# A two-layer recurrent block on eight cores: each engine's order of work set out step by step, and the Gelu table fetched earlier

## The chip, the cores and the metric

The kernel runs on the 8 cores of one Trainium2 chip. Each core takes one of the 8 sequences and all the weights, and the cores don't exchange anything. The metric is the device time of the slowest core, in microseconds (us). The engines are called by their names in the profile: PE (TensorE), DVE (VectorE), ACT (ScalarE), POOL (GpSimd) and SP (SyncE, which issues most transfers).

## The reference

Each sequence has 512 tokens of width 128. Two layers are computed, each as x + s * silu(g):

```python
xn = _layernorm(x)
s = _L0_attn_ref(xn, ...)          # in-projection, 4-tap conv, gated scan with decay 0.9, out-projection
g = _silu(_L0_ffn_ref(xn, ...))    # softmax attention (16 heads of 8, over 128-wide x), layernorm,
                                   # 8 experts: relu(x @ w1[e]) @ w2[e], weighted by a two-level gate, layernorm
x = x + s * g
xn = _layernorm(x)
s = _L1_attn_ref(xn, ...)          # linear attention: relu(q), relu(k), vk = v^T k, out = vk q / norm, projection
g = _silu(_L1_ffn_ref(xn, ...))    # gate: softmax over 15, top 3 kept and renormalised
                                   # h = x @ fc1[e] + b; y += comb[e] * ((gelu(h_g) * h_x * mult) @ fc2[e] + b)
                                   # plus one shared expert of twice the width
x = x + s * g
```

## The kernel before, in words

The 512 tokens are two halves of 256 (`H = 2`, index h). All of softmax attention is cut into 8 items n: 4 groups of 4 heads for each half. For every item there are 8 score products for the maximum (`maxima`, L446, banks 0 and 1) and 8 transposed score products (`scores`, L464, banks 2 and 3), whose Exp on ScalarE writes `probs` (L764). `weighted` (L476) multiplies `probs` with the values into bank 4; ScalarE copies the result to `oT` (L893), TensorE transposes it (L419), and VectorE divides it into `o_n` (L974, L977).

When a half's last item is done its *post* chain follows (`post_at`): transpose of `o_n`, projection with `w_o0` (L513), residual and statistics on VectorE, the inverse square root on GpSimd, `z1`, transpose of `z1`, `x1T` on ScalarE, gate logits (L523), the two-level gate in small VectorE operations with two small Exp on ScalarE (L800, L803), the combine weights `comb`, their transpose (L529) and the bias product (L535).

The 8 experts of layer 0 for each half (`moe0`) are an up group (`expert_up`, L553: two products of 256 columns), the relu `hz` on ScalarE (`expert`, L814), a down group (`expert_down`, L566: four products of 128 columns, shown as eight in the trace) and `add_expert` on VectorE into `acc0` (L1051). Up groups write banks 5, 2 and 3, down groups banks 0 and 1 in turn: `expert_down` waits until the sum before the last has been read.

After a half's eighth expert its *tail* follows (`tail_at`): statistics, `zt`, `zg`, Tanh on ScalarE, product with `s_tok`, new `x_all`, statistics, `xn1`, its transpose, `xT1` and its split into a high and a low part, logits of layer 1 (L587), their Exp for half 0 (L824; for half 1 GpSimd raises e to a power), and then `gate1_at`: the top 3 of 15 into `comb1`, its transpose (L595) and the bias product (L601). Linear attention (`lin_at`, `lin_end_at`: q L608, k and v L612, vk L621, num L629, transposes of `l_on`, projection L640) is laid beside it.

Layer 1's 15 experts and the shared one are 17 *units* for each half (`UNITS`). A unit k has six products of 256 columns (`unit_up`, L663 to L665, banks 2 to 4 in a ring of 3), a Gelu on ScalarE (`gel`, L855), `a1` on VectorE (L1179), a second product (`unit_down`, L678, banks 0 and 1) and its sum into `acc1` on VectorE (L1197). `unit_down` of unit k waits until the sums up to k - 2 are made. The weights `fc1` are split into high and low parts by ScalarE casts (L900, L904) and VectorE subtractions (L1258), which lie between the experts. `fin_at` closes a half: `z1`, a Tanh, `fw`, `x_all`, and the transfer out.

What sets the order: every engine runs one loop over steps s (`for s in range(END)`), and in each step it issues what is due by tables of numbers. Before, most tables hold one number for a whole thing, and the engines follow it by fixed offsets: expert e of half h has the step `MOE0[h][e]` for the up group on TensorE and hz on ScalarE, and 3 steps later (`DOWN0`) for the down group and `add_expert`. `post_step` and `tail_step` turn a step into a place in the post or tail chain, by `POST_SLOTS` or `TAIL_SLOTS` steps for each place. An engine does its work strictly in the order of issue, so a wait of one instruction holds all that stands behind it. The trace shows one ACT_TABLE_LOAD at the start and one ahead of the first Gelu.

Of the kernel before, what the change touches and what calls it, by code (L numbers as in the profile page):

```python
# [18 lines left out]
P = 128  # L19
# [7 lines left out]
NG = NH // 4  # L27
# [14 lines left out]

EARLY = 4
WARM = [8, 1, 1]
ATT_END = ITEMS * NI + LAG + 6
MOE0 = [[ATT_END + o for o in (-14, -12, -10, -5, -2, 0, 3, 6)],  # L50
        [ATT_END + o for o in (11, 13, 16, 17, 19, 20, 22, 25)]]
# [10 lines left out]
POST_AT = {"onT": 0, "on_sb": 1, "proj": 2, "r1": 2, "rstd1": 4, "z": 5, "turn2": 6, "x1": 7, "logits": 8, "group": 9,
           "gexp": 10, "expert": 11, "eexp": 12, "comb": 13, "cturn": 17, "cT": 18, "bias": 19}
POST_SLOTS = [1.5, 1.0]
POST0 = [ITEMS * (NG - 1) + OUTPUT + 3, ITEMS * (NI - 1) + OUTPUT + 3]
TAIL_AT = {"stats2": 0, "z2": 2, "gain": 3, "tanh": 4, "w": 5, "ws": 6, "stats3": 7, "xn1": 9, "turn4": 10, "xT1": 10,
           "logits1": 12, "lsub": 11, "lexp": 14}
GATE1_AT = {"lsum": 12, "score": 15, "top8": 17, "rep": 18, "mask": 18, "tsum": 19, "comb": 21, "cturn1": 23, "cT1": 23,
            "bias1": 27}
SPLIT1 = [ATT_END - 8 + 2 * i for i in range(1 + (E1 + 1) // 2)]  # L70
TAIL_SLOTS = [1.0, 1.5]
DOWN0 = 3
TAIL0 = [MOE0[0][-1] + 4, MOE0[1][-1] + 4]
GATE1 = [TAIL0[0] - 1, TAIL0[1] + 14]
RING, DOWN, ADD = 3, 5, 6
BIAS1 = 10
LIN_AT = {"q": 12, "kv": 15}
LIN_END = TAIL0[1] + 26
LIN2_AT = {"vk": 0, "vk_sb": 0, "num": 3, "on": 3, "oT": 6, "oT_sb": 7, "pr": 9, "s1": 10}
FIN_AT = {"tanh": 0, "gate": 1}  # L80
FIN0 = [FFN1[0] + 2 * UNITS + 5, FFN1[1] + 2 * UNITS + 6]

# [65 lines left out]
def build(nc, d, out):  # L148
    with ExitStack() as ctx:
# [105 lines left out]
        fw = sb("fw", [P, TH, P])  # L255

# [82 lines left out]

        def post_step(h, s):  # L340

            steps = [p for p in range(30) if POST0[h] + int(p * POST_SLOTS[h]) == s]
            return steps[0] if steps else None

        def tail_step(h, s):

            steps = [p for p in range(30) if TAIL0[h] + int(p * TAIL_SLOTS[h]) == s]
            return steps[0] if steps else None
# [25 lines left out]
        def before_bias(h):  # L374

            return sum(MOE0[h][e] + DOWN0 < POST0[h] + int((POST_AT["bias"] + 1) * POST_SLOTS[h]) for e in range(E0))

# [37 lines left out]
        def _(pe):  # L415
# [64 lines left out]
            def ssm_at(s):  # L480
                for i in range(2):
# [6 lines left out]
                    if s == AT[f"z{i}"] + SECOND:  # L488
# [81 lines left out]
            def moe0(s):  # L570
                if moe0_at(s):
                    expert_up(*moe0_at(s))
# [929 lines left out]
```

## Time and profile before

| | |
|---|---|
| runs shown | 195.55, 196.05, 209.3 us; median 196.05 |
| profiled execution | 195.7 us |
| its span, slowest core | 193.9 us; the cores 190.6 to 193.9 |
| PE busy | 173.7 us (90%) |
| PEld (weight loads) busy | 126.4 us (65%) |
| DVE busy | 136.8 us (71%) |
| ACT busy | 97.2 us (50%) |
| POOL busy | 66.2 us (34%) |
| transfers | 8.42 MB, nearly all in the first seventh of the span |

The span is from the first to the last instruction of a core. Busy times overlap; the share of one engine is over the whole span. A wait in brackets behind a row of the timeline is the idle time of that engine ahead of it, with the instruction that released it. "PEclk" is the TensorE clock granted, as a share of 2.4 GHz. Of a PE row the recorded time runs on past the moment at which the next row begins.

### The profile page before, as it was taken

To read this page: it belongs to the slowest core of one execution; us is meant where nothing else is said; L and a number is where in the kernel's file an instruction comes from. 1 tells how busy PE (TensorE), PEld (TensorE's weight loads), DVE (VectorE), ACT (ScalarE), POOL (GpSimd) and SP (SyncE) were. 2 spreads that over 40 slices of the span, in tenths; PEclk is the share of its full clock that TensorE was granted. 3 is DMA by queue.
4 is the path that set the end of the run, shared out by engine and by line. 5 is a ranking of instruction groups with operands and counts; after the bars stand their busy time and mean duration, and the time that the engine had idled before them with its cause. 6 is when DMAs were issued, how large, how long until landed. Compare 5 with 4: busy or idle time off the path is not lost.

```text
span 193.9 us, 3440 instructions; the slowest of 8 cores (190.6 to 193.9 us)
## 1 busy us (share of the span) xinstructions
PE 173.7 (90%) x1120; PEld 126.4 (65%) x1120; DVE 136.8 (71%) x398; ACT 97.2 (50%) x203; POOL 66.2 (34%) x85
## 2 busy tenths in 40 slices
PE   7998987989898989997997978999898999899980
PEld 6652343535454555554774967899787999799970
DVE  2226889786676778865134588865789879988884
ACT  2164447764556545667866554544632442434320
POOL 5300469999575763544000051110021360000000
PEclk9999669999999999999999699999999999999997
DMA  5999970000000000000000000000000000000000
GB/s 95 271 357 286 365 265 0 3 2 3 0 0 3 0 0 3 0 0 0 3 2 0 3 2 0 0 0 3 0 0 5 0 0 3 0 27 5 2 0 27
DMA packets 4175, 8.42 MB, mean 43 GB/s; under 512 B 807, under 2 KB 3006, under 8 KB 3774
## 3 DMA queue, kind: packets, MB, share of 16 engines
q1 hardware_dynamic: 3598, 7.75, 12.6%
q10 hardware_dynamic: 560, 0.46, 1.1%
q8 instruction: 9, 0.15, 0.3%
q14 instruction: 8, 0.07, 0.1%
HBM read 7.94 MB, written 0.26 MB: 42 GB/s over the span
## 4 chain that ended last, share of the span: by engine, by line
PE 77%; DVE 9%; issue 5%; ACT 5%; POOL 2%; POOLq 0%; ACTq 0%; DVEq 0%
PE bank L464 8%; PE bank L476 8%; PE bank L678 7%; PE bank L446 7%; PE bank L566 7%; PE bank L553 6%; PE bank L429 4%; PE bank L419 4%; PE bank L424 4%; PE bank L663 4%; PE bank L665 4%; PE bank L664 4%; DVE nm L945 2%; POOL uc L1341 1%; DVE acc L1197 1%
## 5 line engine op out<-in xcount | busy, mean ns | idle before, releaser
L945 DVE TENSOR_REDUCE nm<-bank 128x1 f32<-128x512 f32 x64 | 42.7, 686 | 16.6 <-PE bank L446 16.5
L764 ACT ACTIVATE probs<-bank 128x512 f32<-128x512 f32 x64 | 37.1, 599 | 25.9 <-PE bank L464 25.7
L464 PE MATMUL bank<-qx,ks 128*128 128x512 f32 x64 | 32.3, 510 | 1.2 <-ACT probs L764 0.8
L855 ACT ACTIVATE gel<-bank,vec 128x256 f32<-128x256 f32 x34 | 16.0, 474 | 28.1 <-PE bank L665 27.3
L446 PE MATMUL bank<-ks,qm 128*128 128x512 f32 x56 | 25.1, 455 | 1.3 <-DVE nm L945 1.2
L678 PE MATMUL bank<-fc,a 128*128 128x128 f32 x120 | 18.9, 280 | 1.6 <-DVE acc L1197 1.4
L1280 POOL TENSOR_SCALAR rstd<-mv 128x2 f32<-128x2 f32 x8 | 1.8, 226 | 53.4 <-DVE mv L927 53.4
L1327 POOL TENSOR_TENSOR qx<-qs,vec 128x512 fp32r<-128x512 f32 x16 | 17.2, 1093 | 8.3 <-DVE qs L952 8.3
L464 PEld LDWEIGHTS bank<-qx,ks 128*128 128x128 f32 x64 | 12.0, 188 | 11.4 <-issue 9.7
L566 PE MATMUL bank<-w,hz 128*128 128x128 f32 x128 | 18.0, 286 | 1.2 <-ACT hz L814 1.2
L1179 DVE SCALAR_TENSOR_TENSOR a<-bank,vec,gel 128x256 f32<-128x256 f32 x34 | 16.3, 480 | 3.9 <-issue 2.1
L566 PEld LDWEIGHTS bank<-w,hz 128*128 128x128 f32 x128 | 17.2, 200 | 2.6 <-ACT hz L814 2.0
L1197 DVE SCALAR_TENSOR_TENSOR acc<-bank,comb,acc 128x128 f32<-128x128 f32 x60 | 18.0, 343 | 0.3 <-PE bank L678 0.2
L814 ACT ACTIVATE hz<-bank,vec 128x256 f32<-128x256 f32 x32 | 13.3, 470 | 9.3 <-PE bank L553 6.0
L678 PEld LDWEIGHTS bank<-fc,a 128*128 128x128 f32 x120 | 15.9, 191 | 2.6 <-issue 1.6
L553 PE MATMUL bank<-x1T,w 128*128 128x256 f32 x64 | 17.3, 397 | 0.0
L1303 POOL TENSOR_TENSOR qm<-qs,vec 128x1024 fp32r<-128x1024 f32 x7 | 13.3, 1897 | 11.6 <-DVE qs L939 11.6
L476 PE MATMUL bank<-probs,v_aug 128*32 128x256 f32 x256 | 17.1, 385 | 0.0
L446 PEld LDWEIGHTS bank<-ks,qm 128*128 128x128 f32 x56 | 11.1, 199 | 8.7 <-DVE nm L945 4.3
L1051 DVE SCALAR_TENSOR_TENSOR acc<-bank,comb,acc 128x128 f32<-128x128 f32 x32 | 9.7, 344 | 10.0 <-PE bank L566 9.8
L553 PEld LDWEIGHTS bank<-x1T,w 128*128 128x128 f32 x64 | 11.6, 196 | 1.4
L476 PEld LDWEIGHTS bank<-probs,v_aug 128*32 128x32 f32 x256 | 6.6, 109 | 7.8 <-issue 3.5
(208 smaller groups left out, 330.8 us busy)
## 6 DMA issues: line engine op xcount, KB each, us to landing
w<-in_w SPq DMA_DIRECT2D x2, 1024.0 KB, 9.7
fc<-in_fc SPq DMA_DIRECT2D x1, 1920.0 KB, 15.3
fc<-in_fc SPq DMA_DIRECT2D x1, 960.0 KB, 17.7
rows<-in_rows SPq DMA_DIRECT2D x1, 512.0 KB
w_k<-in_w_k SPq DMA_DIRECT2D x1, 256.0 KB, 4.5
w_q<-in_w_q ACTq DMA_DIRECT2D x1, 256.0 KB, 6.6
w_dt<-in_w_dt SPq DMA_DIRECT2D x1, 256.0 KB, 5.6
sfc<-in_sfc SPq DMA_DIRECT2D x1, 256.0 KB, 9.9
```

What stands on the lines that cost most here:

```text
L446: pe.matmul(ps_m[i % 2][:], q, k, start=True, stop=True).then_inc(s_made, 1)
L464: pe.matmul(ps_t[j % 2][:], ks[:, g, kt * P:(kt + 1) * P], qx[:, n % 2, 2 * rp:2 * rp + 2, :], start=True, stop=True).then_inc(t_made, 1)
L476: mm = pe.matmul(ps_o[32 * r:32 * r + 32, 0:SH], v_aug[:, kt, 4 * g + r, :], probs[:, 2 * kt + r // 2, r % 2 * SH:(r % 2 + 1) * SH], start ...
L553: mm = pe.matmul(ps_z(k)[:, SH * c:SH * (c + 1)], w1[:, e, c * P:(c + 1) * P], x1T[:, h, :], start=True, stop=True)
L566: mm = pe.matmul(ps_y[k % 2][:, t * P:(t + 1) * P], hz[:, k % 2, c, t * P:(t + 1) * P], w2[:, e, c, :], start=(c == 0), stop=(c == 1))
L678: mm = pe.matmul(ps_y[k % 2][:, t * P:(t + 1) * P], a1[:, k % RING, t * P:(t + 1) * P], w, start=True, stop=True)
L764: a.activation(probs[:, j % ITEMS, :], ps_t[j % 2][:], ACT.Exp, scale=SCALE).then_inc(exp_done, 1)
L855: a.activation(gel[:, k % RING, :], ps_g[k % RING][:, 0:SH], ACT.Gelu, bias=bias).then_inc(gelu_done, 1)
L945: v.tensor_reduce(nm[:, n % 2, t, r:r + 1], ps_m[i % 2][:], AX, ALU.max, negate=True).then_inc(s_read, 1)
L1179: v.scalar_tensor_tensor(out=a1[:, k % RING, :], in0=ps_g[k % RING][:, SH:S], scalar=bias, in1=gel[:, k % RING, :], op0=ALU.add, op1=ALU.m ...
L1197: ins = v.scalar_tensor_tensor(out=sums, in0=ps_y[k % 2][:, t * P:(t + 1) * P], scalar=1.0 if u < 2 else comb1[:, TH * h + t, u - 2:u - 1] ...
L1327: p.tensor_tensor(qx[:, n % 2, 2 * rp:2 * rp + 2, :], q, one.unsqueeze(2).broadcast_to([P, 2, SH]), ALU.mult).then_inc(qx_made, 1)
```

## The change

Every thing that an engine does gets a step of its own in a table, for each half, expert and item. The loop over steps, the instructions, their data and their semaphores remain. Nothing is computed in another way. Of the expert tables, the one that all four engines followed is now four (the weights' splitting likewise has one for ScalarE and one for VectorE):

```diff
-MOE0 = [[ATT_END + o for o in (-14, -12, -10, -5, -2, 0, 3, 6)],
-        [ATT_END + o for o in (11, 13, 16, 17, 19, 20, 22, 25)]]
+UP = [[71, 73, 76, 88, 89, 105, 107, 112],
+      [123, 126, 134, 136, 137, 145, 154, 169]]
+HIDDEN = [[71, 73, 92, 96, 102, 103, 106, 116],
 ...
             def moe0(s):
-                if moe0_at(s):
-                    expert_up(*moe0_at(s))
-                if moe0_at(s - DOWN0):
-                    expert_down(*moe0_at(s - DOWN0))
+                if moe0_at(UP, s):
+                    expert_up(*moe0_at(UP, s))
+                if moe0_at(DOWN, s):
+                    expert_down(*moe0_at(DOWN, s))
```

Two activations are added on ScalarE, both of one column into a new tile `idle`, and a wait in the q product that holds at once there:

```diff
+        idle = sb("idle", [P, 1])
 ...
             def lin_at(h, s):
                 if s == LIN_AT[h]["q"]:
                     pe.wait_ge(gb.read, gb.start(f"lq_{h}"))
+                    pe.wait_ge(ga.read, ga.full(f"turn4_{h}"))
 ...
                     a.activation(lg[:, 1, :, 0:E1], lg[:, 0, :, 0:E1], ACT.Exp).then_inc(gate1[h].sem, 1)
+                    a.activation(idle[:], idle[:], ACT.Gelu)
 ...
                 a.copy(up[:, i, 3:3 + S], ps_t[i][:]).then_inc(u_read, 1)
+            a.activation(idle[:], vec[:, 0:1], ACT.Identity)
             act.wait_ge(v_made, 1)
```

GpSimd's and SyncE's instructions and their order are unchanged. TensorE's order is the same up to its last eight `scores` products. What follows shows three places, and two more in words. Lines behind the change are some 7 to 10 higher in number: L553 becomes L560, L566 L573, L419 L426, L814 L822, L893 L903.

**TensorE, from the last attention item's oT transpose to the transpose of z1 of half 1.** L553 are up groups and L566 down groups, L513 is the projection. Before, from the oT transpose on:

```order
L419 MATMUL bank7<-ident,oT 128x128 x2
L553 MATMUL bank2<-x1T,w1 128x256 x2
L566 MATMUL bank1<-w2,hz 128x128 x4
L419 MATMUL bank6<-ident,o_n 128x128 x2
L553 MATMUL bank3<-x1T,w1 128x256 x2
L513 MATMUL bank6<-w_o0,o_nT 128x128 x2
L566 MATMUL bank0<-w2,hz 128x128 x4
L553 MATMUL bank2<-x1T,w1 128x256 x2
L566 MATMUL bank1<-w2,hz 128x128 x4
L419 MATMUL bank6<-ident,z1 128x128 x2
```

Now, from the row behind the oT transpose on:

```order
L560 MATMUL bank2<-x1T,w1 128x256 x2
L573 MATMUL bank0<-w2,hz 128x128 x4
L426 MATMUL bank6<-ident,o_n 128x128 x2
L573 MATMUL bank1<-w2,hz 128x128 x4
L520 MATMUL bank6<-w_o0,o_nT 128x128 x2
L560 MATMUL bank3<-x1T,w1 128x256 x2
L560 MATMUL bank2<-x1T,w1 128x256 x2
L573 MATMUL bank0<-w2,hz 128x128 x4
L573 MATMUL bank1<-w2,hz 128x128 x4
L560 MATMUL bank3<-x1T,w1 128x256 x2
L573 MATMUL bank0<-w2,hz 128x128 x4
L426 MATMUL bank6<-ident,z1 128x128 x2
```

Two up groups and one down group more stand between the projection (w_o0) and the transpose of z1; the oT transpose itself has one down group fewer ahead of it.

**ScalarE, the end of attention.** probs are the last Exp, stack_a and qs the casts of weights, hz the relu of an expert (bank5 twice are experts 2 and 3 of half 0). Before:

```order
L764 ACTIVATE probs<-bank2 128x512
L900 CAST stack_a<-sfc1 128x512
L764 ACTIVATE probs<-bank3 128x512
L806 COPY cT<-bank6 8x256
L904 CAST qs<-fc1 128x512
L814 ACTIVATE hz<-bank5,vec 128x256 x2
L893 COPY oT<-bank4 128x256
L904 CAST qs<-fc1 128x512 x2
L814 ACTIVATE hz<-bank2,vec 128x256 x2
```

Now:

```order
L772 ACTIVATE probs<-bank2 128x512
L910 CAST stack_a<-sfc1 128x512
L772 ACTIVATE probs<-bank3 128x512
L914 CAST qs<-fc1 128x512
L814 COPY cT<-bank6 8x256
L822 ACTIVATE hz<-bank5,vec 128x256 x2
L903 COPY oT<-bank4 128x256
L914 CAST qs<-fc1 128x512
L822 ACTIVATE hz<-bank5,vec 128x256 x2
```

The oT copy stood behind the hz of expert 3, and stands behind that of expert 2 now.

**TensorE, from the end of unit 2 to the transpose of comb1 of half 0.** L663 to L665 (now L671 to L673) are units' first products, L678 (L686) their second ones. Before:

```order
L663 MATMUL bank4<-xT1_hi,qs 128x256
L664 MATMUL bank4<-xT1_lo,qs 128x256
L665 MATMUL bank4<-xT1_hi,qm 128x256
L595 MATMUL bank7<-ident,comb1 15x128 x2
L678 MATMUL bank0<-sfc2,a1 128x128 x2
```

Now, from two rows later in unit 2:

```order
L672 MATMUL bank4<-xT1_lo,qs 128x256
L673 MATMUL bank4<-xT1_hi,qm 128x256
L620 MATMUL bank6<-w_qkv1,xT1 128x256 x2
L686 MATMUL bank0<-sfc2,a1 128x128 x2
L671 MATMUL bank2<-xT1_hi,qs 128x256
L672 MATMUL bank2<-xT1_lo,qs 128x256
L673 MATMUL bank2<-xT1_hi,qm 128x256
L671 MATMUL bank2<-xT1_hi,qs 128x256
L672 MATMUL bank2<-xT1_lo,qs 128x256
L673 MATMUL bank2<-xT1_hi,qm 128x256
L686 MATMUL bank1<-sfc2,a1 128x128 x2
L602 MATMUL bank7<-ident,comb1 15x128 x2
```

The k and v product (w_qkv1), the second products of units 0 and 1 and the six of unit 3 now stand ahead of the comb1 transpose, which was next behind unit 2.

Two more places in words. ScalarE's table load stood directly ahead of the first Gelu, behind the copies lk and lv of half 0. Now it stands directly behind the small Exp of layer 1's gate, followed by the one-column Gelu, the hz of the last expert and the Gelus of units 0 to 3; the copies lk and lv come later. And on VectorE half 0's tail and half 1's layer-0 gate are interleaved: the statistics of acc0 stood ahead of the gate's last five operations (those that make comb), and zt and the two zg behind them, followed by the `add_expert` of expert 0 of half 1. Now the statistics stand behind the gate's first three operations, and zt and zg ahead of its last five, and two further tail operations (on tht and zt) behind them, all ahead of that `add_expert`.

## Rows read from the trace of the kernel before

**Rows 1.** Cores view: span and mean granted TensorE clock, of two cores

```profile
core 0: 193.9 us, clock 0.968
...
core 3: 193.7 us, clock 0.976
```

**Rows 2.** Windows, core 0: stretch, length, busy us (PE, PEld, DVE, ACT, POOL), PEclk

```profile
90.00:105.00 15.00, 14.14 (x118) 9.27 (x110) 5.33 (x21) 10.25 (x23) 0.35 (x1) 1.00 0.01 2
105.00:110.00 5.00, 4.12 (x17) 3.76 (x18) 2.22 (x6) 2.71 (x8) 0.00 (x0) 0.66 0.01 3
110.00:140.00 30.00, 27.14 (x186) 24.51 (x184) 22.59 (x92) 17.09 (x42) 5.21 (x8) 1.00 0.00 1
140.00:155.00 15.00, 13.23 (x103) 12.38 (x104) 13.47 (x51) 5.15 (x13) 3.60 (x5) 1.00 0.01 2
155.00:170.00 15.00, 14.42 (x120) 13.87 (x119) 13.36 (x55) 6.08 (x15) 3.42 (x1) 1.00 0.01 1
170.00:189.60 19.60, 18.91 (x155) 18.08 (x153) 16.85 (x53) 6.66 (x14) 0.00 (x0) 1.00 0.03 8
```

**Rows 3.** Windows view of core 3, one stretch, columns as above

```profile
105.00:110.00 5.00, 3.81 (x23) 3.21 (x23) 2.35 (x7) 3.19 (x8) 0.00 (x0) 1.00 0.02 3
```

**Rows 4.** Timeline, TensorE of core 3: start, us, line, tiles, [idle before]

```profile
107.34 0.44 PE L419 MATMUL bank<-ident,oT 128*128 128x128 f32 x2 [1.19 <-ACT oT L893]
```

**Rows 5.** Timeline, TensorE of core 0, 91 to 167 us, columns as above

```profile
91.71 0.47 PE L464 MATMUL bank<-qx,ks 128*128 128x512 f32 x1 [0.54 <-ACT probs L764]
...
105.88 0.44 PE L419 MATMUL bank<-ident,oT 128*128 128x128 f32 x2 [1.19 <-ACT oT L893]
...
107.79 1.92 PE L566 MATMUL bank<-w,hz 128*128 128x128 f32 x8
...
110.65 0.61 PE L513 MATMUL bank<-w_o,o_nT 128*128 128x128 f32 x4
...
115.13 0.44 PE L419 MATMUL bank<-ident,z 128*128 128x128 f32 x2 [1.22 <-DVE z L932]
115.40 1.03 PE L553 MATMUL bank<-x1T,w 128*128 128x256 f32 x4
116.27 1.05 PE L566 MATMUL bank<-w,hz 128*128 128x128 f32 x8
117.16 0.51 PE L523 MATMUL bank<-w_gate,x1T 128*128 128x12 f32 x4
...
121.56 1.16 PE L566 MATMUL bank<-w,hz 128*128 128x128 f32 x8 [1.17 <-ACT hz L814]
...
140.82 0.39 PE L595 MATMUL bank<-ident,comb 128*15 128x128 f32 x2 [1.19 <-DVE comb L1142]
...
149.06 0.68 PE L678 MATMUL bank<-fc,a 128*128 128x128 f32 x4 [0.94 <-DVE acc L1197]
...
166.11 0.41 PE L419 MATMUL bank<-ident,l_on 128*128 128x128 f32 x2 [0.47 <-ACT l_oT L847]
```

**Rows 6.** Timeline, VectorE of core 0

```profile
114.47 0.60 DVE L932 TENSOR_SCALAR z<-r,mv,rstd 128x128 f32<-128x128 f32 x2
```

**Rows 7.** Timeline, ScalarE of core 0, 104 to 181 us

```profile
104.72 0.84 ACT L814 ACTIVATE hz<-bank,vec 128x256 f32<-128x256 f32 x2 [1.68 <-PE bank L553]
105.45 0.37 ACT L893 COPY oT<-bank 128x256 f32<-128x256 f32 x1
...
120.57 0.21 ACT L803 ACTIVATE g<-g 128x8 f32<-128x8 f32 x1 [1.71 <-DVE g L1020]
...
137.46 1.28 ACT L855 ACT_TABLE_LOAD   x1
138.75 1.38 ACT L855 ACTIVATE gel<-bank,vec 128x256 f32<-128x256 f32 x3
...
178.85 0.48 ACT L855 ACTIVATE gel<-bank,vec 128x256 f32<-128x256 f32 x1 [0.69 <-PE bank L665]
180.02 0.48 ACT L855 ACTIVATE gel<-bank,vec 128x256 f32<-128x256 f32 x1 [0.69 <-PE bank L665]
```

More of the change, by code:

```diff
@@ L62 @@
[L62 to L75, printed above, removed]
-BIAS1 = 10
[L77 to L81, printed above, removed]
+UNITS = 17
+SHIFT = [10, 18, 26, 34, 42, 50, 58, 66]
@@ new lines @@
+POST_AT = [{"onT": 53, "on_sb": 54, "proj": 56, "r1": 56, "z": 60, "turn2": 62, "x1": 63, "logits": 65, "group": 66,
+            "gexp": 68, "expert": 69, "eexp": 72, "comb": 77, "cturn": 78, "cT": 83, "bias": 86, "bias_add": 87},
+           {"onT": 91, "on_sb": 102, "proj": 102, "r1": 102, "z": 110, "turn2": 118, "x1": 120, "logits": 122,
+            "group": 125, "gexp": 128, "expert": 128, "eexp": 128, "comb": 132, "cturn": 143, "cT": 147, "bias": 149,
+            "bias_add": 153}]
+UP = [[71, 73, 76, 88, 89, 105, 107, 112],
+      [123, 126, 134, 136, 137, 145, 154, 169]]
@@ new lines @@
+GATE1_AT = [{"lsum": 157, "score": 162, "top8": 162, "rep": 163, "mask": 165, "tsum": 167, "comb": 171,
+             "cturn1": 181, "cT1": 181, "bias1": 184, "bias1_sb": 195},
+            {"lsum": 205, "score": 205, "top8": 207, "rep": 211, "mask": 212, "tsum": 213, "comb": 215,
+             "cturn1": 225, "cT1": 226, "bias1": 227, "bias1_sb": 227}]
+LIN_AT = [{"q": 155, "q_sb": 161, "kv": 178, "kv_sb": 185},
+          {"q": 193, "q_sb": 193, "kv": 195, "kv_sb": 195}]
+LIN2_AT = [{"vk": 198, "vk_sb": 199, "num": 200, "on": 200, "oT": 205, "oT_sb": 205, "pr": 208, "s1": 208},
+           {"vk": 217, "vk_sb": 196, "num": 203, "on": 204, "oT": 207, "oT_sb": 208, "pr": 211, "s1": 224}]
@@ L84 @@
+FFN1 = [173, 206]
+RING = 3
+UNIT_DOWN = 5
+UNIT_ADD = 6
+BIAS1 = 10
+FIN_AT = [{"tanh": 218, "gate": 224},
+          {"tanh": 250, "gate": 254}]
+END = 256
 class Uses:
@@ L338, in ffn1_at @@
             return None
[L340 to L348, printed above, removed]
         def fc1_pair(i):
@@ L374, in before_bias @@
         def before_bias(h):
-            return sum(MOE0[h][e] + DOWN0 < POST0[h] + int((POST_AT["bias"] + 1) * POST_SLOTS[h]) for e in range(E0))
+            return sum(SUM[h][e] < POST_AT[h]["bias_add"] for e in range(E0))
         def ps_z(k):
@@ L530, in post_at @@
                     mm.then_inc(gb.made, 1)
-                if p == POST_AT["bias"]:
+                if s == POST_AT[h]["bias"]:
                     pe.wait_ge(gb.read, gb.start(f"bias_{h}"))
```

290 lines of the change are left out of this document (151 added, 139 removed), and 6 rows, old and new, of tables (AT, TAIL_AT).

## The prediction

> **What bounds the kernel now.** Four views were read in this order. First the cores: core 0 is the slowest with 193.9 us, and core 3 reaches 193.7 at a higher mean clock [rows 1]. The profiled execution took 195.7 us, so 1.8 us lie around the span; the median of the three runs shown is 196.05, 0.35 above it. Then the windows of core 0 from 90 us on, where the order first changes: TensorE is busy in 73.05 of 80 us up to 170 [rows 2], and idle for only 6.95. It is the bound, and an order can give back little but its waits. Then the timeline of TensorE, which puts names to the waits: 6.72 of the 6.95 us are seven places [rows 5]. I call them **G** (a score product waits 0.54 for an exponential), **A** (the last oT transpose, 1.19), **B** (the transpose of z1, 1.22), **C** (an expert's second product waits for hz, 1.17), **D** (the transpose of comb1, 1.19), **E** (a unit's second product waits for the sums in acc1, 0.94) and **F** (the last l_on transpose, 0.47). Last the timeline of ScalarE, for what stands ahead of the releasers.
>
> Two things correct the idle column. A group's recorded time runs past the start of the next: an up group is recorded at 1.03 and the next starts 0.87 behind it, a down group at 1.05 and the next 0.89 behind [rows 5]. So a wait is about 0.16 longer than its idle says. And the clock: on core 0 the granted clock is 0.66 in the stretch 105 to 110, a mixture of 1.2 and 2.4 GHz, against 1.00 before and after [rows 2]; the down group there is recorded at 1.92 [rows 5]. Core 3 has 1.00 in that stretch with the same 1.19 us wait [rows 3, 4]. From the last oT transpose to the end core 0 takes 193.9 - 105.88 = 88.0 us and core 3 193.7 - 107.34 = 86.4 [rows 1, 4, 5]. The slow stretch costs 1.6 us, on some cores only, and core 3 is as late without it. So the sum is made on core 3, since the slowest core counts.
>
> **The change, part by part.** TensorE's rows are alike up to the last eight score products, and GpSimd's whole order is unchanged: nothing is to be gained before 91 us. No arithmetic is removed, so TensorE's busy work stays.
>
> *Last attention item (G, A).* An up group (0.87) now stands where G's wait was, but the score products still alternate with exponentials, so I leave 0.3 of 0.70 as waits spread over them: gain 0.4. At A, ScalarE used to take the oT copy behind the hz of the fourth expert: that hz waited until 104.72, and the copy came at 105.45, ending TensorE's wait at 105.88 [rows 7, 5]. Now the copy stands ahead of that hz, directly behind the hz of the third expert. It needs only the last weighted products, and between those and the transpose TensorE has the bias product and an up group, at least 0.87, against 0.43 from the copy's start to the transpose. Gain 1.35, the whole. If the preceding hz pair is late by its own 0.84, 0.4 of this stays.
>
> *The z1 transpose (B).* From the projection to the transpose 4.48 us pass (110.65 to 115.13), a chain over VectorE and GpSimd whose last part is the normalisation at 114.47 [rows 5, 6]. The new order puts three up and three down groups between the two: 3 x 0.87 + 3 x 0.89 = 5.28. That covers 4.48: gain 1.38. Without the cover, nothing.
>
> *The gate of half 1 (C).* From the logits (117.16) to the waiting down group (121.56) are 4.40 us [rows 5]; before, the work between covered 4.40 - 1.33 = 3.07. Now three up groups and one down group stand there, 3.50, and the logits' own 0.44 (3.07 less two up and one down): 3.94. The two small exponentials (120.57 is the second) still stand ahead of the hz that is waited for [rows 7], so 0.5 stays. New on VectorE: half 0's statistics, zt and zg now stand between the parts of this gate, ahead of add_expert of the next expert; behind that wait are the comb operations, and the down group after next needs the sum. I charge 0.4, an estimate from the three 0.5 us operations that moved ahead of it less the slack of one down group. C gives 1.33 - 0.9 = 0.4. Bounds: 1.33 if VectorE keeps up, and -0.8 if all three operations reach TensorE.
>
> *The Gelu table (part of D).* The load took 1.28 us, from 137.46, and the first Gelu followed at 138.75 [rows 7]; a1 of the first unit, and comb1 behind it in VectorE's order, waited on that. Now it lies behind the one Exp of the tail, with a Gelu of one column behind it. It is followed by the hz of the last expert, which waits for its up group anyway: from the last small Exp to that hz TensorE has the rest of the q product, a down and an up group, 1.76 us and more, against 1.28 and the 0.2 of a tiny activation. Cost 0; if hz is nevertheless held, 0.5 at most. The rows show no time between the load's end and the Gelu behind it. The Trainium skill, *ScalarE: Activation LUTs*, section "What ACT_TABLE_LOAD costs", puts a drain of about 1.38 us beside the 1.28; by it the sum would be about 1.1 us worse. This case's trace does not agree: 137.46 + 1.28 is 138.74, and the Gelu starts at 138.75. The early Identity on one column falls into ScalarE's wait for the v product: 0.
>
> *comb1 (D).* The transpose now stands behind the k and v product and behind the second down group of the units. Between unit 2 and it are that product, a full unit and another down group; a unit's pace is 1.17 (178.85 to 180.02) [rows 7], so the cover is over 1.17 against a wait of 1.35. With a1 no longer held by the load, I take the whole 1.35; bound from below 0.2.
>
> *Unit sums (E).* VectorE is 13.47 us busy in the 15 from 140 [rows 2], and all of half 1's tail is still laid between the units there. I see nothing that shortens it: gain 0, with bounds -1.1 and +1.1.
>
> *l_on (F).* A further group of six unit matmuls stands ahead of the transpose, more than the 0.63 waited: gain 0.6. comb1 and bias1 of half 1, the closing products of half 0 and their VectorE operations move some units later; TensorE is 18.91 busy in the 19.6 us from 170 [rows 2], with VectorE at 16.85, so they find room: cost 0, bound 1.
>
> Sum: 0.4 + 1.35 + 1.38 + 0.4 + 1.35 + 0 + 0.6 = 5.5. Core 3: 193.7 - 5.5 = 188.2. Core 0: 193.9 - 5.5 - 1.6 = 186.8, if its slow stretch goes too. The slowest counts: 188.2 + 1.8 = 190.0, 3% under 196.05.
>
> **The rivals.** *R1, everything opens:* the earlier start of both tails also gives VectorE room at C and E, gain 5.5 + 0.9 + 1.1 = 7.5, time 188.0. For it: half 0's tail now starts earlier against the experts. Against: the busy VectorE from 140.
>
> *R2, VectorE becomes the bound:* waits removed at B and D return as waits for the sums, since the same VectorE work must now be done in less time: 2.7 back, time 192.7. For it: 13.47 of 15 busy. Against: from 110 to 140 it is busy in only 22.59 of 30 [rows 2].
>
> *R3, the clock:* the waits sit elsewhere, and one of the eight cores keeps a stretch at 1.2 GHz behind the last oT transpose or another place: 1.6 more, time 191.6. For it: cores with the same wait differ in it.
>
> *R4, a load that holds ScalarE longer:* behind the small Exp it holds the engine as long again as it is recorded, 1.28 more; less 0.28 of slack (1.76 - 1.28 - 0.2) the last expert's products come 1.0 late: 191.0. It decides if a gap opens behind the load, which the row at 138.75 speaks against. This is the mechanism that the Trainium skill's *ScalarE: Activation LUTs* describes as a drain.
>
> *R5, slower:* the units are paced by VectorE in the second half too. From 140.82 to 149.06, where it carries a tail beside them, TensorE got through five units in 8.24 us, 1.65 each with its waits and the gate's products in it [rows 5]. If all 17 units of half 1, which now carry half 1's moved gate and half 0's close, ran so, 17 x (1.65 - 1.17) = 8.2 us come on top: 198.2, slower than before. It passes 195.7 where these units take over 1.50 us each; over 2% slower needs 1.76.
>
> *R6, no effect:* the moved waits reappear one for one: 195.7.
>
> **How the numbers follow.** Chances: the forecast 0.50, R1 0.18, R2 0.16, R3 0.06, R4 0.05, R5 0.03, R6 0.02. Each case of its own is good for about 1 us either way. The range goes from 187.2 (R1 less 0.8) to 193.2 (R2 and half a microsecond); outside are R5, R6 and edges of R1 and R2, under 2 in 10. About 2% is what a measurement of this kernel can tell from no change; faster by over 2% is below 192.1. The forecast, R1, R3, R4 nearly whole and a quarter of R2 lie there: 0.81. Within 2%: 0.17. Slower: 0.02.
>
> **What would show each step.** A: the last oT transpose starts about 1.4 us earlier than 105.88 on a core that came to 91 us at the same time, without a wait, and the clock stays at 1.00 there. B: no wait at the z1 transpose. C: a wait for hz of about half a microsecond, and one for acc0. Table: one load between the last small Exp and an hz, none before the first Gelu. D: no wait at the comb1 transpose. E: waits for acc1 as long as before. The prediction is wrong if waits for VectorE (acc0, acc1, a1) grow by over 1 us in sum, if a core shows a slow stretch after 91, or if E vanishes.

## The result, and the profile after

The changed kernel took 186.81 and 187.16 us where the kernel before took 194.96 to 196.05: a ratio of 0.956, with a 95% interval from 0.950 to 0.963, so 4.4% faster. (Executions in which the cores of one die ran disturbed are left out of every comparison and median.) The profiled execution took 186.81 us, 1.8 of them around its span of 185.0. The forecast was 190.0, with a range from 187.2 to 193.2: the direction was right, the gain was forecast 3.2 us too small, and both times lie just under the range. Of the seven places six opened about as forecast, or more; the seventh, E, opened against the forecast.

The cores view of the kernel after, the slowest core and one other:

```profile
core 0: 184.3 us, clock 0.976
...
core 2: 185.0 us, clock 0.974
```

The windows of its slowest core, core 2 (columns as in [rows 2]):

```profile
90.00:105.00 15.00, 15.00 (x125) 10.26 (x114) 5.94 (x23) 12.30 (x29) 0.51 (x1) 1.00 0.01 2
105.00:110.00 5.00, 5.00 (x40) 4.79 (x39) 4.74 (x15) 3.53 (x9) 0.66 (x2) 1.00 0.02 3
110.00:140.00 30.00, 29.67 (x210) 26.65 (x209) 25.98 (x108) 16.65 (x42) 5.27 (x9) 1.00 0.00 1
140.00:155.00 15.00, 15.00 (x125) 14.74 (x125) 13.40 (x48) 5.81 (x14) 6.04 (x3) 1.00 0.01 2
155.00:170.00 15.00, 15.00 (x131) 14.92 (x129) 14.03 (x55) 6.67 (x16) 0.00 (x0) 1.00 0.01 3
```

From 90 to 170 us TensorE is idle for 0.33 us, against 6.95 in [rows 2], and the granted clock is 1.00 in every stretch; the stretch at 0.66 has no counterpart on any of the eight cores up to 180 us. (When TensorE has done its last product the clock goes to 0.50 in both kernels, where it costs nothing: from 183 to 185 here, from 192 to 194 on core 0 before.) VectorE is as busy from 140 to 155 as before (13.40 against 13.47).

The timeline of TensorE, core 2, at the places of [rows 5]; what stands in brackets is the idle time ahead and its releaser:

```profile
88.67 0.44 PE L426 MATMUL bank<-ident,oT 128*128 128x128 f32 x2 [0.50 <-ACT oT L903]
...
103.39 0.38 PE L426 MATMUL bank<-ident,oT 128*128 128x128 f32 x2
...
112.19 0.38 PE L426 MATMUL bank<-ident,z 128*128 128x128 f32 x2
...
118.05 1.16 PE L573 MATMUL bank<-w,hz 128*128 128x128 f32 x8 [0.23 <-ACT hz L822]
...
129.28 2.25 PE L573 MATMUL bank<-w,hz 128*128 128x128 f32 x16
131.29 0.36 PE L671 MATMUL bank<-xT_hi,stack_a 128*128 128x256 f32 x1
...
133.50 1.03 PE L620 MATMUL bank<-w_qkv,xT 128*128 128x256 f32 x4
...
135.97 0.38 PE L602 MATMUL bank<-ident,comb 128*15 128x128 f32 x2
...
141.31 0.68 PE L686 MATMUL bank<-fc,a 128*128 128x128 f32 x4
142.54 0.38 PE L426 MATMUL bank<-ident,xn 128*128 128x128 f32 x2
...
157.01 0.38 PE L426 MATMUL bank<-ident,l_on 128*128 128x128 f32 x2
...
179.79 0.68 PE L686 MATMUL bank<-fc,a 128*128 128x128 f32 x4 [0.46 <-DVE acc L1207]
```

No brackets are left at A (103.39), B (112.19), D (135.97), E (141.31) and F (157.01), nor at a score product behind 88.67 (G). C keeps 0.23. The last bracket, in front of the last product of all, was there before too (0.48 on core 0). One second product ahead of it, at 178.64, waits 0.16.

The oT transpose of the sixth attention item (88.67 here) is the last place ahead of the first difference, so it is a good zero. On core 3 of the kernel before it stood here:

```profile
89.97 0.44 PE L419 MATMUL bank<-ident,oT 128*128 128x128 f32 x2 [0.50 <-ACT oT L893]
```

From there to the end of the span core 3 took 193.7 - 89.97 = 103.7 us; after, core 2 takes 185.0 - 88.67 = 96.3 and core 0 96.2. This **closing stretch** repeats between the cores of one kernel within 0.3 us as long as no slow clock falls into it (a clock below 1.00 while TensorE still works), and it is what the experiments are read by. The whole difference is 7.4 us in the closing stretch, 1.3 because the core reached it earlier (88.67 against 89.97), and 0.2 because the slowest core before was core 0 with 193.9 and not core 3: 8.9 us, 195.7 to 186.8. About 1.8 us lie around the span in both.

### The profile page after: what moved, and what is told of

Same layout as the page of the kernel before. It is cut to its first block, busy times and chain, and to the rows that moved or that the text cites. A ratio compares the mean times of both kernels' runs of the same rounds, so it can differ in the third digit from the quotient of the medians.

```text
span 185.0 us, 3444 instructions; the slowest of 8 cores (184.1 to 185.0 us)
## 1 busy us (share of the span) xinstructions
PE 170.3 (92%) x1120; PEld 123.3 (67%) x1120; DVE 136.3 (74%) x398; ACT 97.4 (53%) x205; POOL 65.9 (36%) x85
## 4 chain that ended last, share of the span: by engine, by line
PE 77%; DVE 6%; POOL 4%; issue 4%; DMA 4%; ACT 2%; ACTq 1%; POOLq 0%; DVEq 0%
PE bank L471 8%; PE bank L686 8%; PE bank L483 8%; PE bank L573 8%; PE bank L560 7%; PE bank L453 6%; PE bank L671 4%; PE bank L436 4%; PE bank L673 4%; PE bank L672 4%; DMA w_q<-in_w_q 4%; PE bank L426 3%; POOL uc L1351 2%; DVE nm L955 1%; POOL qx L1337 1%
## 5 line engine op out<-in xcount | busy, mean ns | idle before, releaser
L453 PE MATMUL bank<-ks,qm 128*128 128x512 f32 x56 | 24.5, 441 | 1.4 <-DVE nm L955 1.3
L686 PE MATMUL bank<-fc,a 128*128 128x128 f32 x120 | 18.8, 279 | 0.6 <-DVE acc L1207 0.6
L1207 DVE SCALAR_TENSOR_TENSOR acc<-bank,comb,acc 128x128 f32<-128x128 f32 x60 | 18.1, 342 | 0.3 <-PE bank L686 0.2
L573 PE MATMUL bank<-w,hz 128*128 128x128 f32 x128 | 17.4, 280 | 0.3 <-ACT hz L822 0.2
L822 ACT ACTIVATE hz<-bank,vec 128x256 f32<-128x256 f32 x32 | 13.4, 469 | 8.1 <-PE bank L560 5.4
L573 PEld LDWEIGHTS bank<-w,hz 128*128 128x128 f32 x128 | 15.8, 191 | 2.6 <-ACT hz L822 1.8
L686 PEld LDWEIGHTS bank<-fc,a 128*128 128x128 f32 x120 | 15.9, 190 | 1.4 <-DVE a L1189 0.6
L560 PE MATMUL bank<-x1T,w 128*128 128x256 f32 x64 | 16.1, 382 | 0.0
L560 PEld LDWEIGHTS bank<-x1T,w 128*128 128x128 f32 x64 | 11.4, 190 | 1.3
L765 ACT ACTIVATE stack_a<-bank,vec 128x512 fp32r<-128x512 f32 x8 | 6.2, 776 | 10.1 <-PE bank L436 10.0
```

The costliest lines, as they stand in the source:

```text
L453: pe.matmul(ps_m[i % 2][:], q, k, start=True, stop=True).then_inc(s_made, 1)
L560: mm = pe.matmul(ps_z(k)[:, SH * c:SH * (c + 1)], w1[:, e, c * P:(c + 1) * P], x1T[:, h, :], start=True, stop=True)
L573: mm = pe.matmul(ps_y[k % 2][:, t * P:(t + 1) * P], hz[:, k % 2, c, t * P:(t + 1) * P], w2[:, e, c, :], start=(c == 0), stop=(c == 1))
L686: mm = pe.matmul(ps_y[k % 2][:, t * P:(t + 1) * P], a1[:, k % RING, t * P:(t + 1) * P], w, start=True, stop=True)
L1207: ins = v.scalar_tensor_tensor(out=sums, in0=ps_y[k % 2][:, t * P:(t + 1) * P], scalar=1.0 if u < 2 else comb1[:, TH * h + t, u - 2:u - 1] ...
```

## The experiments

Each kernel was timed in five rounds. "Closing stretch" is read on cores without a slow clock unless the text says otherwise; after has 96.2 to 96.4, before 103.6 to 103.8. "Put back" means the kernel after with that one thing as it was before; of its code the changed table rows are shown.

### The table alone

The kernel before with this line (and the tile `idle` with the Identity that fills it), all orders untouched:

```
     a.activation(lg[:, 1, :, 0:E1], lg[:, 0, :, 0:E1], ACT.Exp).then_inc(gate1[h].sem, 1)
+    a.activation(idle[:], idle[:], ACT.Gelu)
```

> The kernel before with only the Gelu on one column behind the small Exp of the tail (and the Identity that fills its column); every order as before. Theory L, the load was what VectorE and the comb1 transpose (D) waited on, as the prediction's part on the table says: a1 of unit 0 comes up to 1.2 us earlier, D shrinks by about as much, the time falls by 1.0 to 1.3 us, to 194.4 to 194.7. Theory V, VectorE reached that a1 only 0.19 us before it could start (idle of 0.19 ahead of 139.33), because the sum of the last expert ahead of it had itself waited for TensorE: then D shrinks by 0.2, the wait for the sums (E) stays, and the time falls by 0.2, to 195.5. A ScalarE that is held longer by the load would show as a later hz of the last expert: up to 1 us slower.

Ratio to before 1.000 (0.998 to 1.002), 195.3 us. The timeline of VectorE, core 0, and behind it TensorE's comb1 transpose:

```profile
137.99 0.61 DVE L1054 SCALAR_TENSOR_TENSOR acc<-bank,comb,acc 128x128 f32<-128x128 f32 x2 [0.60 <-PE bank L567]
138.51 0.18 DVE L1140 TENSOR_REDUCE gm<-lg 128x2 f32<-128x30 f32 x1
138.72 0.17 DVE L1141 TENSOR_SCALAR gm<-gm 128x2 f32<-128x2 f32 x1
138.81 0.48 DVE L1182 SCALAR_TENSOR_TENSOR a<-bank,vec,gel 128x256 f32<-128x256 f32 x1
```

```profile
140.29 0.39 PE L596 MATMUL bank<-ident,comb 128*15 128x128 f32 x2 [0.92 <-DVE comb L1145]
```

The first Gelu came 1.4 us earlier (at 137.10, which is 48.84 us behind the sixth oT transpose; before 138.75, 50.25 behind it), but a1 gained little: it now follows without a gap, and the gap had been 0.19. D shrank by 0.27 of its 1.19, and at E 0.96 is waited, as before. The closing stretch is 103.3 to 103.5, some 0.3 shorter. What VectorE waited for was the last expert's product (0.60 ahead of 137.99, as before). Theory V holds.

### The order alone

The kernel after without that one line.

> The kernel after without the Gelu on one column, so that the table is loaded again ahead of the first unit's Gelu; all orders as after. Theory L: the first Gelu comes 1.0 to 1.3 us later than 132.27, a1 of unit 0 with it, and behind the cover of the k and v product 0.4 to 1.0 us reach TensorE: 187.2 to 187.8. Theory V: ScalarE is idle between the last hz (about 130.3) and that Gelu, the load starts there without waiting for the unit's product, and nothing moves: 186.8, within 0.2.

187.2 us, ratio 0.958 (0.955 to 0.961), closing stretch 96.2 to 96.3. The timeline of ScalarE, core 2:

```profile
130.04 0.84 ACT L822 ACTIVATE hz<-bank,vec 128x256 f32<-128x256 f32 x2 [1.61 <-PE bank L560]
130.90 1.28 ACT L863 ACT_TABLE_LOAD   x1
132.84 0.47 ACT L863 ACTIVATE gel<-bank,vec 128x256 f32<-128x256 f32 x1 [0.66 <-PE bank L673]
```

The load runs right behind the last hz, ends at 132.18, and the Gelu waits 0.66 more for TensorE's product. With or without the early fetch the time is the same in the new order, and in the old one within what can be told: the whole change is the order.

### A put back

```
-OUTPUT = [26, 34, 42, 50, 58, 66, 72, 95]
+OUTPUT = [26, 34, 42, 50, 58, 66, 72, 97]
```

> The kernel after with the last oT copy on ScalarE behind the hz of the fourth expert, as before; nothing else. By the theory of A: that hz waits for its up group, ends at about 104.3, the copy takes 0.37 more, and the transpose starts at about 104.7 instead of 103.39: a recorded wait of 1.1 to 1.2 us, the time 1.3 us longer, 188.1 to 188.4. Rival (slack behind it takes it up, since the o_n transpose and the projection have work ahead of them): 187.0 to 187.4. Rival (the wait also costs a stretch at a granted clock below 1.00 on some core, as on core 0 before): such a stretch right behind it, 189.8.

189.2 us, ratio 0.969 (0.966 to 0.972). TensorE of core 3, and the windows of that core:

```profile
104.01 0.64 PE L426 MATMUL bank<-ident,oT 128*128 128x128 f32 x2 [1.19 <-ACT oT L903]
```

```profile
100.00:105.00 5.00, 3.81 (x30) 2.52 (x29) 1.49 (x5) 3.78 (x11) 0.00 (x0) 0.91 0.00 0
105.00:110.00 5.00, 5.00 (x30) 4.65 (x29) 3.79 (x10) 1.62 (x4) 0.00 (x0) 0.75 0.01 3
```

The wait is back with exactly its old length. On core 0, at full clock, the closing stretch is 97.6, so it costs 1.4, the 1.35 of the forecast. On cores 3 and 5 the clock falls behind it and the stretch is 99.3, 1.7 more. The slowest core counts, so A with its clock is worth more than its own wait: the time is some 2.2 us above the 187.0 of after, and the rival that counted on the clock came true.

### B put back

```
-           {"onT": 91, "on_sb": 102, "proj": 102, "r1": 102, "z": 110, "turn2": 118, "x1": 120, "logits": 122,
+           {"onT": 91, "on_sb": 102, "proj": 102, "r1": 102, "z": 110, "turn2": 109, "x1": 120, "logits": 122,
```

> The kernel after with the z1 transpose of half 1 earlier on TensorE, behind two up groups and one down group as it stood before instead of three and three; nothing else. By the theory of B: z is ready 4.8 us behind the projection (106.47 to 111.27), the work between covers 3.1, so a recorded wait of about 1.5 us and 1.7 lost there; the gate of half 1 then starts about 1 us sooner against the experts, so the 0.23 wait for hz (C) goes: 188.0 to 188.4. Rival (the chain over VectorE and GpSimd shortens when TensorE stops sending it sums): a wait under 0.8, 187.2 to 187.5.

189.5 us, ratio 0.971 (0.967 to 0.975), closing stretch 98.2 to 98.5, so 2.1 longer. The transpose stands behind two up groups and one down group, 2.63 us of work; the kernel before had one up group and two down groups there, 2.65. TensorE, core 7:

```profile
111.78 0.44 PE L426 MATMUL bank<-ident,z 128*128 128x128 f32 x2 [1.63 <-DVE z L942]
...
113.82 2.25 PE L573 MATMUL bank<-w,hz 128*128 128x128 f32 x16
```

The wait is 1.63 + 0.16, and 0.3 more lies in the pair of down groups recorded at 2.25 (two take 0.89 + 1.05 = 1.94), where the second waits for its hz. C kept its 0.23: only the transpose was moved, the logits kept their place, so the expectation that the gate would start sooner was mistaken. The chain from projection to z is 4.8 us long, and three up and three down groups (5.28) cover it.

### D: the cover on TensorE put back

```
-LIN_AT = [{"q": 155, "q_sb": 161, "kv": 178, "kv_sb": 185},
+LIN_AT = [{"q": 155, "q_sb": 161, "kv": 171, "kv_sb": 185},
-             "cturn1": 181, "cT1": 181, "bias1": 184, "bias1_sb": 195},
+             "cturn1": 178, "cT1": 181, "bias1": 184, "bias1_sb": 195},
```

> The kernel after with the k and v product ahead of unit 0 and the comb1 transpose right behind unit 2's first product, both as before; nothing else. The prediction's theory of D (the cover on TensorE, that product and the second down group, is what opened it): a wait of 0.3 to 1.2 us at the comb1 transpose, 187.3 to 188.1. Theory V (comb1 itself comes earlier, because the last expert's product stands ahead of unit 0 and VectorE takes comb1 ahead of a1; it was done at 133.3 and wanted at 136.0): no wait at all, 186.8, within 0.2.

187.8 us, ratio 0.961 (0.958 to 0.964), closing stretch 96.7 to 96.9. TensorE, core 7:

```profile
133.39 0.38 PE L602 MATMUL bank<-ident,comb 128*15 128x128 f32 x2
...
136.38 0.68 PE L686 MATMUL bank<-fc,a 128*128 128x128 f32 x4 [0.22 <-DVE acc L1207]
...
141.13 0.68 PE L686 MATMUL bank<-fc,a 128*128 128x128 f32 x4 [0.20 <-DVE acc L1207]
```

There is no wait at the transpose, although what the prediction called its cover is gone. Theory V holds on this point: in the new order D does not need the cover. But 0.5 us are lost all the same, which theory V did not expect, at the units' second products: TensorE, less delayed, runs into VectorE's sums. So the k and v product between the units is cover for E.

### E: the last expert's product put back

```
-        [131, 135, 142, 148, 153, 160, 172, 173]]
+        [131, 135, 142, 148, 153, 160, 172, 174]]
```

> The kernel after with the second product of the last expert behind unit 0's first product, as it stood before, instead of ahead of it; nothing else. Theory E1 (the wait for acc1 is gone because VectorE gets the last expert's product 0.7 us earlier against the units): the last expert's sum and all that VectorE does behind it come 0.68 later (one unit's first product less what VectorE waited); the sum of unit 3 was done 0.2 us before TensorE wanted it at 141.31, so a wait of about 0.5 us is back there, 187.3. Theory E2 (it is gone because VectorE's own order lost the copy of bias1 and the two gate operations there): no wait there, 186.8.

187.9 us, ratio 0.961 (0.958 to 0.964), closing stretch 97.0 to 97.2. TensorE, core 1:

```profile
130.93 0.36 PE L671 MATMUL bank<-xT_hi,stack_a 128*128 128x256 f32 x1 [0.24 <-ACT hz L822]
...
142.50 0.68 PE L686 MATMUL bank<-fc,a 128*128 128x128 f32 x4 [0.20 <-DVE acc L1207]
```

The wait for acc1 is back, with 0.20 instead of the 0.5 of theory E1, since unit 0's first product now waits 0.24 for the last hz and so brings TensorE there later. The "no wait" of theory E2 did not come. E1 holds with this second wait added: 0.20 and 0.24, each 0.16 longer than its bracket, make up the 0.8 us that this place is worth. VectorE's own order has its share too, as the next run shows.

### E: VectorE's order put back

```
-GATE1_AT = [{"lsum": 157, "score": 162, "top8": 162, "rep": 163, "mask": 165, "tsum": 167, "comb": 171,
-             "cturn1": 181, "cT1": 181, "bias1": 184, "bias1_sb": 195},
+GATE1_AT = [{"lsum": 157, "score": 162, "top8": 162, "rep": 163, "mask": 165, "tsum": 174, "comb": 176,
+             "cturn1": 181, "cT1": 181, "bias1": 184, "bias1_sb": 183},
-           {"stats2": 170, "z2": 177, "gain": 179, "tanh": 180, "w": 181, "ws": 182, "stats3": 184, "xn1": 187,
+           {"stats2": 175, "z2": 178, "gain": 179, "tanh": 180, "w": 182, "ws": 184, "stats3": 185, "xn1": 188,
```

> The kernel after with VectorE's order at the start of the units as before: the copy of bias1 ahead of the sum of unit 2, the last gate sum behind the last expert's sum, statistics and comb1 of the tail behind a1 of unit 0, and the tail of half 1 laid out as before. TensorE and ScalarE as after. Theory O (VectorE's order is the larger part of what closed E): the copy is 0.34 of work more ahead of the sum of unit 3, the normalisation waits for GpSimd's rstd again (0.5), together 0.8 less the 0.2 of margin: a wait of 0.4 to 0.8 for acc1, 187.4 to 187.8. Theory P (the place of the last expert's product on TensorE is the larger part): a wait under 0.2, 186.8 to 187.1.

189.1 us, ratio 0.967 (0.965 to 0.968), closing stretch 98.1, so 1.8 longer. TensorE and VectorE, core 1:

```profile
137.21 0.68 PE L686 MATMUL bank<-fc,a 128*128 128x128 f32 x4 [0.44 <-DVE acc L1207]
...
142.72 0.68 PE L686 MATMUL bank<-fc,a 128*128 128x128 f32 x4 [0.95 <-DVE acc L1207]
```

```profile
132.53 0.48 DVE L1189 SCALAR_TENSOR_TENSOR a<-bank,vec,gel 128x256 f32<-128x256 f32 x1 [0.39 <-ACT gel L864]
...
134.88 0.60 DVE L942 TENSOR_SCALAR zt<-acc,mv,rstd 128x128 f32<-128x128 f32 x2 [0.52 <-POOL rstd L1292]
...
139.28 0.42 DVE L1155 COPY bias<-bank 128x256 f32<-128x256 f32 x1 [0.38 <-PE bank L608]
```

The wait of E is back whole (0.95), with a second one ahead of it. Theory O holds, and more than it said. VectorE is the engine that sets the pace here, and it stood still for three others: 0.39 for a Gelu, 0.52 for GpSimd's rstd, 0.38 for TensorE's bias product, and then spent 0.34 on the copy. That makes 1.63 of the 1.8 us. (In the kernel before itself the Gelu held it for 0.19 and the bias product not at all; its rows are shown further down.) In the order of after, the same stretch of VectorE has statistics and comb1 where it waited for the Gelu, two a1 where it waited for rstd, and the copy only six units later.

### Both edits of E together

> Both edits together: VectorE's order at the start of the units as before, and the last expert's second product behind unit 0's first product as before. If these two things hold the whole of E, the wait for acc1 is back at 0.8 to 1.0 us (0.94 before), the time 188.0 to 188.6. If a third thing held it (TensorE reaches the place later than before for the k and v product that is now between the units), the wait stays at or under 0.5, 187.5.

189.5 us, ratio 0.971 (0.969 to 0.972), closing stretch 98.4 to 98.6: waits for acc1 of 0.70 and 0.97 on core 6. The time is above what was expected, and the effects don't add (1.8 and 0.8 give 2.2); that both let VectorE come late for the same product is the likely reason.

### VectorE's whole order put back

With VectorE's order of before kept to the very end, the engines wait for one another in a circle and such a kernel never ends, so there is no time for it. Here VectorE runs in the order of before only up to the end of half 1's tail, the other engines in that of after:

```
 def _(dve):
+    globals().update(TABLES_DVE)   # the slots of before for VectorE's steps
```

> TensorE's and ScalarE's orders and the early table as after; VectorE's order as before up to the end of half 1's tail (the close of half 0 and the gate of half 1 stay as after). Theory T (the covered waits are TensorE's and ScalarE's doing; VectorE's own order matters where its sums are waited for): no wait at the last oT transpose, at most half a microsecond at the transposes of z1 and comb1, a wait for acc1 of 0.5 to 1.2 us at the units' second products, about 1 us around the gate of half 1: 188.3 to 189.5. Rival V2 (VectorE's order carries much of the whole, since half 0's tail now comes earlier on it): waits of over 3 us in sum between 115 and 135 us, 190 or more. Rival V3 (its order matters nowhere): 187.0.

199.0 us, ratio 1.020 (1.016 to 1.023): about 2% slower than before. TensorE, core 5:

```profile
108.55 0.44 PE L616 MATMUL bank<-ident,o_n 128*128 128x128 f32 x2 [2.61 <-DVE o_n L1180]
...
126.63 1.13 PE L750 MATMUL bank<-x1T,w 128*128 128x256 f32 x4 [1.66 <-ACT hz L1013]
...
133.13 0.69 PE L616 MATMUL bank<-ident,xn 128*128 128x128 f32 x2 [1.86 <-DVE xn L1135]
```

Even on core 7, the only one whose clock stays at 1.00 there, the closing stretch is 105.4, 1.7 longer than before's. Rival V2 holds (3.76 us of waits from 115 to 135 us): VectorE's order has to follow the others'. In the first of these waits its o_n stands behind sums and splits that now come later; in the second a Tanh on ScalarE waits for VectorE's zg, with the hz that TensorE needs behind it.

### C taken away, and where it went

```
-            "group": 125, "gexp": 128, "expert": 128, "eexp": 128, "comb": 132, "cturn": 143, "cT": 147, "bias": 149,
+            "group": 125, "gexp": 128, "expert": 128, "eexp": 129, "comb": 132, "cturn": 143, "cT": 147, "bias": 149,
-          [120, 133, 141, 144, 146, 151, 158, 164]]
+          [120, 128, 141, 144, 146, 151, 158, 164]]
```

> The kernel after with the hz of the second expert of half 1 ahead of the second small exponential of its gate on ScalarE (it could start at 115.9, ScalarE is idle for 1.22 us there); nothing else. By the theory of C (the hz that TensorE waits for stands behind an exponential that waits for VectorE): the 0.23 wait is gone, 0.39 gained: 186.4 where after is 186.8. Rival (the second exponential comes later for it and the gate with it, or the next product waits for its sum): 186.8.

187.0 us, ratio 0.957 (0.956 to 0.958), closing stretch 96.2: no gain. TensorE, core 0:

```profile
118.89 2.28 PE L560 MATMUL bank<-x1T,w 128*128 128x256 f32 x8
121.19 1.13 PE L573 MATMUL bank<-w,hz 128*128 128x128 f32 x8
```

The bracket at C is gone, and the pair of up groups behind it is recorded at 2.28 where after has 1.89 on that core: the 0.39 moved into it, behind the next hz. Two further edits of ScalarE's order were tried for a version that beats both kernels.

The first of them:

```
-OUTPUT = [26, 34, 42, 50, 58, 66, 72, 95]
+OUTPUT = [26, 34, 42, 50, 58, 65, 72, 95]
```

> That edit, and the oT copy of the sixth attention item on ScalarE ahead of the exponential in front of it, which waited for its score product (1.10 us idle ahead of 87.75, while the weighted products of the item had ended at 86.8): the 0.50 wait at 88.67 is gone as well. If both waits are on TensorE's path, 0.39 + 0.66 = 1.05 gained: 185.8. If the exponential behind the copy is pushed, a score product waits instead: 186.2 to 186.5.

It brings the sixth oT copy ahead of an exponential: 187.2 us, ratio 0.960 (0.956 to 0.964). The wait at the sixth transpose shrank from 0.50 to 0.37, now for VectorE; from the fifth oT transpose to the end are 103.4 to 103.5 us where after has 103.7 to 104.0. That 0.3 does not show in the time.

The second goes on top of it:

```
-          [120, 128, 141, 144, 146, 151, 158, 164]]
+          [120, 133, 137, 144, 146, 151, 158, 164]]
```

> Both edits of ScalarE's order as in the run ahead of this one, and the hz of the third expert of half 1 also ahead of the Tanh of half 0's tail, which waits for VectorE (1.23 us idle ahead of 118.85 there, with this hz behind it and TensorE's next up group waiting for it). In the run ahead the wait for hz at C had gone and the time with it had not: if it only moved to that up group, taking the Tanh out of the way gives the 0.39 now: from the fifth oT transpose to the end 103.1 us, where after has 103.8 and the run ahead 103.5; the time 186.3. Rival (TensorE is then held at the next place by VectorE's comb of the gate or by the tail that comes later with the Tanh): 103.5 again, 186.8.

The hz now stands ahead of the Tanh: 187.0 us, ratio 0.959 (0.955 to 0.964). TensorE, core 0:

```profile
118.77 1.89 PE L560 MATMUL bank<-x1T,w 128*128 128x256 f32 x8
121.06 1.13 PE L573 MATMUL bank<-w,hz 128*128 128x128 f32 x8 [0.40 <-DVE acc L1061]
```

The up groups are back at 1.89, and the 0.40 stands one group later, for the sum of an earlier expert. So the 0.39 of C belongs to none of the releasers that were named in turn. VectorE has no bracket of its own from 116.1 us up to that sum, which says that it paces the stretch; that less work or another order on VectorE would free it was not tried. No version beat the kernel after by more than the measurement can tell.

## Why the prediction was right or wrong

On cores without a slow clock, stretch by stretch (core 3 before, core 2 after). Two of the bounds on core 3, where unit 0 and xn1 of half 1 begin, are:

```profile
136.06 0.47 PE L663 MATMUL bank<-xT_hi,stack_a 128*128 128x256 f32 x1
...
150.17 0.44 PE L419 MATMUL bank<-ident,xn 128*128 128x128 f32 x2
```

The raw lengths are 17.37 and 14.72, 28.72 and 27.90, 14.11 and 11.25, 43.53 and 42.46; the gains are corrected for groups that changed sides: a down group (0.89) left the first stretch for the second, the k and v product (0.87) left the second for the third, and the last expert's down group left the third for the second.

| stretch | forecast | measured |
|---|---|---|
| sixth to last oT transpose (G, A) | 1.75 | 1.76 |
| last oT transpose to unit 0 (B, C) | 1.78 | 1.73 |
| unit 0 to xn1 of half 1 (D, E) | 1.35 | 2.84 |
| xn1 to the end (F and the rest) | 0.6 | 1.07 |
| sum | 5.5 | 7.4 |

**G and A** came as worked out, **B** by its cover; putting A and B back costs 1.4 and 2.1. **C** was put at a gain of 0.4, with half a microsecond left for hz and 0.4 for new sums. The trace shows 0.23 for hz and none for acc0, and yet the stretch with B and C came out at the forecast: about 0.6 was given back in pieces that have no bracket of their own. So the forecast of this stretch was met with a wrong split, partly by luck. Core 2 of after shows the two largest pieces:

```profile
113.75 1.97 PE L560 MATMUL bank<-x1T,w 128*128 128x256 f32 x8
115.79 1.16 PE L573 MATMUL bank<-w,hz 128*128 128x128 f32 x8
```

Two up groups take 2.04 from start to start here and 2 x 0.87 elsewhere, and the two down groups from 129.28 take 2.01 up to unit 0 at 131.29 and 2 x 0.89 elsewhere: 0.5 together. What holds them was not tested.

**The table** cost nothing, as forecast, and the prediction's reading that it gave a good part of D back was wrong: alone it gives some 0.3 us in the closing stretch and nothing that the time can show. R4 did not happen. The timeline of ScalarE of after, core 2:

```profile
127.64 0.23 ACT L832 ACTIVATE lg<-lg 128x30 f32<-128x30 f32 x1
127.89 1.28 ACT L833 ACT_TABLE_LOAD   x1
129.18 0.20 ACT L833 ACTIVATE idle<-idle 128x1 f32<-128x1 f32 x1
```

The small Exp ends at 127.87, the load runs from 127.89 to 129.17 and the Gelu on one column starts at 129.18. The Trainium skill, *ScalarE: Activation LUTs*, section "What ACT_TABLE_LOAD costs", puts about 1.38 us of drain beside the load; this trace does not agree, as none stands ahead of the load or behind it.

**D** opened whole, and its reason was one of two that would each do. With the last expert's product and VectorE's order both as before, the cover alone keeps the comb1 transpose without a wait (no bracket there in the run with both edits of E); without the cover, those two keep it so.

**E is the step that failed.** "I see nothing that shortens it: gain 0" was wrong by 1.1 us (0.94 and 0.16), and the stretch from unit 0 to xn1 by 1.5. The prediction read VectorE's busy time (13.47 of 15) as a load that an order can't change. The timeline of VectorE before, core 0, had the answer:

```profile
139.33 0.48 DVE L1179 SCALAR_TENSOR_TENSOR a<-bank,vec,gel 128x256 f32<-128x256 f32 x1 [0.19 <-ACT gel L855]
...
141.68 0.60 DVE L932 TENSOR_SCALAR zt<-acc,mv,rstd 128x128 f32<-128x128 f32 x2 [0.52 <-POOL rstd L1282]
...
145.63 0.42 DVE L1145 COPY bias<-bank 128x256 f32<-128x256 f32 x1
```

In the old order VectorE stood still for a Gelu (0.19) and for rstd (0.52), and carried a copy that nobody needed yet (0.33, from 145.63 to the next row at 145.96): 1.04 ahead of the sum that TensorE waits for at E, where the wait is 1.1. With VectorE's old order back in the kernel after, 1.8 us are lost; with the old place of the last expert's product, 0.8. By its own test, "or if E vanishes", the prediction was wrong here. The last stretch gave 0.5 more than forecast too, and what gave it stays open.

**The core that counts.** The forecast gain of 5.5 was 1.9 too small, and the other 1.3 of the 3.2 us is where the sum was started: core 3, which reached the sixth oT transpose at 89.97, while the slowest core of the profiled execution after did at 88.67. The change does not touch what lies ahead of that place, so between these two executions this is chance. Over many executions it is not only that. The prediction left the slow stretch out of the gain, because core 3 was as late without it. Of the 46 executions of the kernel before to which the experiments were compared, 33 have as their slowest core one with a mean clock of 0.966 to 0.968, the level of core 0 in [rows 1], whose slow stretch is seen. The longest span is 193.6 on average, and 192.8 when such cores are left aside. So the slow stretch is worth about 0.8 us of the time, an estimate from these spans; and 192.8 less the 185.2 of after is 7.6, near the 7.4 of the closing stretch.

**R3, the clock,** did not come: no core kept a slow stretch, as the forecast had assumed. R2 and R5 did not come either; VectorE had gaps to close. R1's 7.5 is the size that was measured, but only half its reason: E opened, C did not open whole, and other small gaps did.

## What to carry to other kernels

Where one engine is nearly always busy beside the bound, look in its timeline for what it waits on, not only for how busy it is: a wait of 0.4 us there, ahead of a sum that the bound needs, costs as much as one on the bound itself. Before a bracketed wait is counted as gain, ask what stands behind its releaser: the last 0.23 of C went through three releasers without giving anything back. And move all engines' orders together: half of this change alone, with VectorE left as it was, is slower than no change.

## What the runs showed of the hardware that was not expected

In these runs the length of a wait alone does not tell whether the granted clock falls behind it. With the wait of 1.19 us at the last oT transpose, two of the eight cores of the profiled execution show a clock below 1.00 right behind it, in each of the three kernels that have that wait (before, the table alone, A put back: 0.66 to 0.94 in stretches of 5 us, with 0.50 in the middle), and it costs them 1.5 to 1.8 us of the closing stretch. With 2.61 us at the o_n transpose six of eight show one behind it. With 1.63 at the z1 transpose none of the eight does. None of the other nine kernels shows one from 90 to 180 us.

The other executions have only the span and the mean clock of each core. They agree in the main: of the 368 cores in the 46 executions of the kernel before that were compared, 68 stand at 0.966 to 0.968; with B put back, one core of 48 stands out (190.0 us at 0.970). So at the z1 transpose a slow stretch seems rare and not impossible. The cores of one execution run the same program with the same waits, so what picks the cores is open.
